# Last layer's attention on one core: the values' products of a step stand ahead of the next scores

## The chip, the cores and the metric

The kernel runs on one core of a Trainium2 chip. The metric is the device time of one execution in microseconds (us). The engines, by the names that the profile gives them, are PE (TensorE, matmul; its weight loads are PEld), DVE (VectorE), ACT (ScalarE), POOL (GpSimd) and SP (SyncE, which issues the transfers). Each runs its own list of instructions in order, and they wait for one another by semaphores.

## The reference

The reference is four transformer layers one after the other on x of 16 sequences x 256 tokens x 128. Each layer is `x = x + attention(layernorm(x)) + ffn(layernorm(x))`, all in float32. The change lies in the last layer's attention, which is this (scale 1/8, 16 heads of 64):

```python
q = (x @ Wq).reshape(N, S, HEADS, HEAD_DIM).transpose(0, 2, 1, 3)   # k, v alike; S = 256
logits = jnp.einsum('nhid,nhjd->nhij', q, k) * scale
causal = 1000000000.0 * (jnp.tril(jnp.ones((S, S))) - 1.0)
attn = jax.nn.softmax(logits + causal[None, None, :, :], axis=-1)
out = jnp.einsum('nhij,nhjd->nhid', attn, v)
return out.transpose(0, 2, 1, 3).reshape(N, S, HEADS * HEAD_DIM) @ Wo + bo
```

Its feed-forward part is one 128x128 matrix and a low-rank pair, which the kernel folds to one matrix (`w_eff`).

## The kernel before

The last layer goes over the tokens in 8 passes of 512 tokens (two sequences), and in each pass over 8 pairs of heads. One pass and one pair are a *group* g; there are N = 64 of them. A group has four *units* (two sequences by two heads), each a causal 256x256 score matrix kept as two blocks: `Q0` (128 queries by 128 keys) and `Q1` (128 queries by 256 keys).

The work of a group is spread over several *steps* s, a pipeline written out by hand. Each engine has the same loop `for s in range(-1, N + 4)` (L2276 PE, L2334 ACT, L2415 DVE, L2466 POOL), and the order in its body is the order in which that engine does the work. In step s:

- PE, in this order: `scores(s-1)` (L2221, L2224), `weighted(s-3)` (L2236, L2240: the values times the softmax weights), `turned(s-2)` for units 0 and 1 (L2249: the weights transposed), `project("q", s)` (L2201 to L2203), `turned` for units 2 and 3, `project("k", s)`, `output(s-3)` (L2261 to L2263, three products with Wo, added up over the pass in one bank), and `values(s+1)` (L2210 to L2212). When s-3 is a pass's first group `output` has one product more (L2256), in every eighth step from s = 11 the pass before is transposed back (L2269), and in s = 6, 14, ... the next pass's x is transposed (L2193), both ahead of `values`.
- DVE: `maxima(s-1)` for the four units (L2389, L2390), the copy of the turned weights for units 0 and 1 (L2399) with a reciprocal between them (L2394), `heads_rest(s-3)` (L2404), the copies for units 2 and 3, another reciprocal.
- ACT: exponentials of units 0 and 1 of s-1 (L2304, L2305), `heads_out(s-3)` (L2310), exponentials of unit 2, the copy of q (L2315), exponentials of unit 3, the copy of k (L2315), in s = 6, 14, ... two copies of the turned x (L2326, L2327), in s = 10, 18, ... the copy of a pass's sum (L2331), and last the copy of the values (`values_out(s+1)`, L2321).
- POOL: the weights' normalisation (L2461). SP: two stores per pass (L2481).

What holds a step's pieces apart, in the names of the code: `scores(g)` waits until ACT has copied k of g (`taken(pe, "k", g)`, L2215). `weighted(g)` waits for the four copies of g's turned weights, for the values and for the heads that were in its bank before:

```python
past(pe, s_te, UNITS * (g + 1))                    # L2229
taken(pe, "v", i * PAIRS + j // 4 * 4 + 3)         # L2230
past(pe, s_or, g)                                  # L2231
```

By L2230 it wants four value tiles at a time, so that `weighted(0)`, `weighted(4)`, `weighted(8)` and so on, in steps 3, 7, 11, ..., 63 (16 of them), each need the tile whose products PE issued last in the step before. `output(g)` waits for DVE's `heads_rest(g)` (L2259), `turned(g, u)` for the weights of POOL and for `maxima(g+1, u)`, which empties the bank it writes. The results of `project`, `values`, `turn` and `turned_back` go through two banks in turn (`ring`, L2180): each waits until the one two before it in the list of L2144 to L2153 has been copied out. In a plain step the list reads q, k, v, so v waits for q; where an x to be turned (t) or a pass turned back (b) stands between k and v, v waits for k.

Of the kernel before, what the change touches and what calls it, by code (L numbers as in the profile page):

```python
# [76 lines left out]
def past(eng, count, n):  # L77

    if n > 0:
        eng.wait_ge(count.s, count.base + n)  # L80


def program(nc, ins, out):
# [3 lines left out]
    with ctx:  # L87
# [2026 lines left out]
        def last_layer():  # L2114

            L = W["l3"]
            N = N16
# [54 lines left out]
            def taken(eng, kind, n):  # L2172

                if kind == "b":
                    past(eng, o_e, n + 1)
                else:
                    past(eng, r_taken, act_rank[item[kind, n]] + 1)

            def pe_(pe):
# [6 lines left out]
                def turn(i):  # L2186
                    to = ring("t", i)
                    if i == 0:
                        pe.wait_ge(ended["next_normed"].s, ended["next_normed"].at(PASSES - 1, 0))
                    else:  # L2190
                        past(pe, ln_x, i + 1)
                    for t in range(4):
                        mm = pe.transpose(to[:, t * 128:(t + 1) * 128], xnc[:, t, :], ident)  # L2193
                    mm.then_inc(r_full.s, 1)

                def project(kind, g):
                    to, n = ring(kind, g), "qk".index(kind)
                    i, j = divmod(g, PAIRS)
                    x, xr, ws = x_hi[i % 2], x_lo[i % 2], slice(j * 128, (j + 1) * 128)
                    past(pe, xs_s, i + 1)  # L2200
                    pe.matmul(to, qk_hi3[:, n, ws], x, start=True, stop=False)  # L2201
                    pe.matmul(to, qk_hi3[:, n, ws], xr, start=False, stop=False)  # L2202
                    pe.matmul(to, qk_lo3[:, n, ws], x, start=False, stop=True).then_inc(r_full.s, 1)  # L2203

                def values(c):
                    to = ring("v", c)
                    i, h, t = values_of(c)
                    ts, ws = slice(t * 128, (t + 1) * 128), slice(h * 512, (h + 1) * 512)
                    past(pe, xs_s, i + 1)
                    pe.matmul(to, x_hi[i % 2][:, ts], wv_hi3[:, ws], start=True, stop=False)  # L2210
                    pe.matmul(to, x_hi[i % 2][:, ts], wv_lo3[:, ws], start=False, stop=False)
                    pe.matmul(to, x_lo[i % 2][:, ts], wv_hi3[:, ws], start=False, stop=True).then_inc(r_full.s, 1)  # L2212

                def scores(g):
                    taken(pe, "k", g)  # L2215
                    for p in range(2):
                        past(pe, s_te, UNITS * (g - 2) + 2 * p + 2)
                        at = p * 256
                        for n in range(2):
                            r = slice(64 * n, 64 * n + 64)  # L2220
                            pe.matmul(PS[2 * p + n][:, Q0], qs[r, at:at + 128], ks[r, at:at + 128], start=True, stop=True, skip_group_check=True)  # L2221
                        for n in range(2):
                            r = slice(64 * n, 64 * n + 64)
                            pe.matmul(PS[2 * p + n][:, Q1], qs[r, at + 128:at + 256], ks[r, at:at + 256], start=True, stop=True,  # L2224
                                      skip_group_check=True).then_inc(s_f.s, 1)

                def weighted(g):
                    i, j = divmod(g, PAIRS)
# [3 lines that stand above are left out]
                    v, at = v_sb[j // 4], j % 4 * 128  # L2232
                    for p in range(2):
                        for n in range(2):
                            r, h = slice(64 * n, 64 * n + 64), slice(at + n * HD, at + (n + 1) * HD)
                            pe.matmul(HEADS_OUT[r, p * 256:(p + 1) * 256], v[:, 2 * p, h], pt[2 * p + n][:, 0:256], start=True, stop=False,  # L2236
                                      skip_group_check=True)
                        for n in range(2):
                            r, h = slice(64 * n, 64 * n + 64), slice(at + n * HD, at + (n + 1) * HD)
                            mm = pe.matmul(HEADS_OUT[r, p * 256 + 128:(p + 1) * 256], v[:, 2 * p + 1, h], pt[2 * p + n][:, 256:384], start=False, stop=True,  # L2240
                                           skip_group_check=True)
                    mm.then_inc(s_pv.s, 1)

                def turned(g, u):
                    past(pe, s_nm, UNITS * g + u + 1)
                    if g + 1 < N:
                        past(pe, s_mx, UNITS * (g + 1) + u + 1)
                    for c, to in ((2, 0), (0, 1), (1, 2)):
                        mm = pe.transpose(PS[u][:, to * 128:(to + 1) * 128], pr[g % 2][u][:, c * 128:(c + 1) * 128], ident)  # L2249
                    mm.then_inc(s_t.s, 1)  # L2250

                def output(g):
                    i, j = divmod(g, PAIRS)
                    if j == 0:
                        past(pe, y_s, i)
                        pe.matmul(ACC[:, :], w_eff, xnT, start=True, stop=False, skip_group_check=True)  # L2256
                    if g == 0:
                        past(pe, w_lo, 1)
                    past(pe, s_or, g + 1)  # L2259
                    ws = slice(j * 128, (j + 1) * 128)  # L2260
                    pe.matmul(ACC[:, :], wout_hi[:, ws], ot_hi[g % 2], start=False, stop=False, skip_group_check=True)  # L2261
                    pe.matmul(ACC[:, :], wout_hi[:, ws], ot_lo[g % 2], start=False, stop=False, skip_group_check=True)
                    pe.matmul(ACC[:, :], wout_lo[:, ws], ot_hi[g % 2], start=False, stop=(j == PAIRS - 1), skip_group_check=True).then_inc(o_f.s, 1)  # L2263

                def turned_back(i):
                    to = ring("b", i)
                    past(pe, y_s, i + 1)
                    for t in range(4):
                        mm = pe.transpose(to[:, t * 128:(t + 1) * 128], yT[:, t * 128:(t + 1) * 128], ident)  # L2269
                    mm.then_inc(r_full.s, 1)  # L2270
# [3 lines left out]
                pe.wait_ge(qk_rest, 4)  # L2274
                pe.wait_ge(weights_rest, 3)
                for s in range(-1, N + 4):  # L2276
                    if 0 <= s - 1 < N:
                        scores(s - 1)
                    if 0 <= s - 3 < N:
                        weighted(s - 3)  # L2280
                    if 0 <= s - 2 < N:
                        turned(s - 2, 0)
                        turned(s - 2, 1)
                    if 0 <= s < N:
                        project("q", s)
                    if 0 <= s - 2 < N:
                        turned(s - 2, 2)
                        turned(s - 2, 3)
                    if 0 <= s < N:
                        project("k", s)  # L2290
                    if 0 <= s - 3 < N:
                        output(s - 3)
                    if s >= 0 and (s + 2) % PAIRS == 0 and s + 2 < N:
                        turn((s + 2) // PAIRS)
                    if s >= 11 and (s - 11) % PAIRS == 0:
                        turned_back((s - 11) // PAIRS)
                    if s + 1 < N:
                        values(s + 1)
# [178 lines left out]
            def sp_(sp):  # L2477
                for i in range(PASSES):
                    past(sp, o_e, i + 1)
                    for n in (4 * i, 4 * i + 2):  # L2480
                        sp.dma_start(out_v[:, n:n + 2, :], x_sb[:, n:n + 2, :]).then_inc(stored, 16)  # L2481

            pe_prog.append(pe_)
            act_prog.append(act_)
            dve_prog.append(dve_)
# [127 lines left out]
```

## Time and profile before

| | |
|---|---|
| median of 3 runs | 1997.01 us (1996.1 to 1997.82) |
| the profiled execution | 1996.68 us |
| its span | 1994.3 us |
| PE busy over the span | 1828.8 us (92%) |
| DVE, ACT, POOL busy | 1413.0 (71%), 1205.5 (60%), 1043.8 us (52%) |
| steps of the last layer with scores, start of the first to start of the last | 1508.02 to 1974.62 us |

How to read it: the profile has one row per instruction with its start and length, or groups of them; PE's lengths overlap, since a matmul starts before the one ahead of it has ended, so that steps are counted from start to start. A row such as `[0.63 <-PE bank L2212]` says that the engine had been idle for 0.63 us, until line 2212 on PE released it. The clock is PE's granted clock, 1.00 being the full one.

### The profile page before, as it was taken

The numbers are of one execution on the slowest core, as the hardware profiler recorded it, in microseconds if no ns is written. First come the engines' busy times: TensorE is split into PE (matmuls) and PEld (weight loads), VectorE is DVE, ScalarE is ACT, GpSimd is POOL, SyncE is SP. The second block draws the span as 40 slices with busy tenths as digits, with TensorE's granted clock in tenths as the row PEclk, the third lists the DMA queues.
The fourth block names the chain that finished last, engine by engine and source line by source line (L and its number), as shares of the span: only waits on it lengthen the run. The fifth ranks groups of instructions, "written<-read, shape, count | busy, mean of one in ns | idle before, by whom it ended". The sixth has DMA issues, their size and how long they took to land.

```text
span 1994.3 us, 40791 instructions
## 1 busy us (share of the span) xinstructions
PE 1828.8 (92%) x13210; PEld 1343.8 (67%) x13210; DVE 1413.0 (71%) x4862; ACT 1205.5 (60%) x3497; POOL 1043.8 (52%) x1489
## 2 busy tenths in 40 slices
PE   5788787559999999999999899999998999999998
PEld 2556565347777777777776666666666777777776
DVE  6999974457777777777776666666665777777776
ACT  3444243247667676676665455555556787777785
POOL 3111345838888888888887311111114555555554
PEclk9888689879999999999999999999999999999999
DMA  6100014530102201021110000000000000000000
GB/s 194 31 1 2 2 24 127 89 96 17 39 10 96 66 17 38 10 41 28 17 37 29 1 1 1 1 1 1 1 1 1 7 2 7 7 7 7 7 2 12
DMA packets 74976, 53.66 MB, mean 27 GB/s; under 512 B 7056, under 2 KB 72976, under 8 KB 73872
## 3 DMA queue, kind: packets, MB, share of 16 engines
q1 hardware_dynamic: 69136, 46.73, 8.4%
q0 software_dynamic: 5632, 4.33, 1.6%
q8 instruction: 109, 1.79, 0.4%
q14 instruction: 99, 0.81, 0.1%
HBM read 40.30 MB, written 10.75 MB: 26 GB/s over the span
## 4 chain that ended last, share of the span: by engine, by line
PE 58%; DVE 11%; ACT 7%; issue 4%; POOL 2%; DMA 0%; POOLq 0%; DVEq 0%; ACTq 0%
PE bank L2249 4%; PE bank L2236 3%; PE bank L1305 3%; PE bank L2224 3%; PE bank L1280 2%; PE bank L1292 2%; PE bank L2221 2%; PE bank L1277 2%; ACT work L1395 2%; ACT work L1396 2%; PE bank L1818 2%; PE bank L1747 2%; PE bank L2201 1%; PE bank L2202 1%; PE bank L2203 1%
## 5 line engine op out<-in xcount | busy, mean ns | idle before, releaser
L2461 POOL TENSOR_TENSOR work<-work 128x128 f32<-128x128 f32 (+1 forms) x512 | 244.3, 508 | 221.0 <-DVE work L2394 221.0
L1615 POOL TENSOR_TENSOR work<-work 128x128 f32<-128x128 f32 (+1 forms) x512 | 246.5, 513 | 84.8 <-DVE work L1532 84.1
L1546 DVE SCALAR_TENSOR_TENSOR work<-bank,w_f 128x512 f32<-128x512 f32 x128 | 88.2, 689 | 105.3 <-PE bank L1328 62.5
L2399 DVE COPY work<-bank 128x384 f32<-128x384 f32 x256 | 133.9, 544 | 17.5 <-PE bank L2249 17.3
L1406 ACT ACTIVATE l_squares_hi<-work 128x512 fp32r<-128x512 f32 x128 | 80.3, 628 | 106.2 <-PE bank L1339 87.8
L1537 DVE COPY work<-bank 128x384 f32<-128x384 f32 x256 | 133.6, 543 | 15.4 <-PE bank L1305 15.4
L2304 ACT ACTIVATE work<-work 128x128 f32<-128x128 f32 x256 | 100.5, 393 | 60.0 <-DVE work L2390 60.0
L1396 ACT ACTIVATE work<-work 128x256 f32<-128x256 f32 x256 | 127.0, 496 | 0.0
L2305 ACT ACTIVATE work<-work 128x256 f32<-128x256 f32 x256 | 126.9, 496 | 0.0
L2093 POOL TENSOR_TENSOR work<-work,minus_half 128x4 f32<-128x4 f32 x8 | 8.4, 1052 | 225.1 <-DVEq L1963 225.1
L1395 ACT ACTIVATE work<-work 128x128 f32<-128x128 f32 x256 | 100.7, 393 | 42.2 <-DVE work L1528 42.2
L2389 DVE CUSTOM_DVE_ANT_0 work<-bank,mask 128x128 f32<-128x128 f32 x256 | 73.4, 287 | 71.9 <-PE bank L2224 71.9
L1305 PE MATMUL bank<-w_const,work 128*128 128x128 f32 x768 | 109.3, 277 | 1.3 <-POOL work L1615 0.2
L323 POOL TENSOR_TENSOR w_l<-qk,w_const 128x304 f32<-128x304 f32 x16 | 12.2, 764 | 185.4 <-ACT qk L427 185.4
L2249 PE MATMUL bank<-w_const,work 128*128 128x128 f32 x768 | 108.1, 277 | 0.1
L2390 DVE CUSTOM_DVE_ANT_0 work<-bank,mask 128x256 f32<-128x256 f32 x256 | 107.3, 419 | 0.0
L1528 DVE CUSTOM_DVE_ANT_0 work<-bank,mask 128x256 f32<-128x256 f32 x256 | 107.2, 419 | 0.0
L1305 PEld LDWEIGHTS bank<-w_const,work 128*128 128x128 f32 x768 | 86.5, 140 | 23.0 <-issue 13.9
L441 ACT ACTIVATE w_l<-bank 76x512 f32<-76x512 f32 x128 | 70.9, 589 | 51.3 <-PE bank L811 51.0
L2249 PEld LDWEIGHTS bank<-w_const,work 128*128 128x128 f32 x768 | 86.6, 140 | 20.3 <-issue 11.0
L1527 DVE CUSTOM_DVE_ANT_0 work<-bank,mask 128x128 f32<-128x128 f32 x256 | 73.1, 286 | 37.0 <-PE bank L1280 37.0
L1624 POOL TENSOR_TENSOR l_squares_lo<-work,l_squares_hi 128x512 fp32r<-128x512 f32 x64 | 81.9, 1279 | 5.0
(416 smaller groups left out, 5927.0 us busy)
## 6 DMA issues: line engine op xcount, KB each, us to landing
w_f<-gates SPq DMA_DIRECT2D x64, 256.0 KB, 5.2
w_l<-in_l SPq DMA_DIRECT2D x1, 3210.5 KB, 14.8
w_l<-in_l SPq DMA_DIRECT2D x2, 1540.0 KB, 7.9
w_f<-in_f SPq DMA_DIRECT2D x1, 3072.0 KB, 14.3
x_sb<-in_x SPq DMA_DIRECT2D x4, 512.0 KB, 5.7
normed_rows<-work SPq DMA_DIRECT2D x1, 2048.0 KB, 9.3
even_experts<-x_sb SPq DMA_DIRECT2D x8, 256.0 KB, 3.6
residual<-x_sb SPq DMA_DIRECT2D x1, 2048.0 KB, 9.7
```

Source lines behind the costliest of these rows:

```text
L1305: mm = pe.transpose(PS[u][:, to * 128:(to + 1) * 128], pr[g % 2][u][:, c * 128:(c + 1) * 128], ident)
L1395: act.activation(w[:, Q0], w[:, Q0], ACT.Exp, scale=-1.0, bias=nmx[:, g % 2, u, 0:1], accum_out=sm[:, g % 2, u, 0:1])
L1396: act.activation(w[:, Q1], w[:, Q1], ACT.Exp, scale=-1.0, bias=nmx[:, g % 2, u, 1:2], accum_out=sm[:, g % 2, u, 1:2]).then_inc(s_ex.s, 1)
L1528: dve.tensor_tensor_reduce(w[:, Q1], PS[u][:, Q1], mask1[:, Q1], -1.0, BIG, ALU.add, ALU.min, nmx[:, g % 2, u, 1:2]).then_inc(s_mx.s, 1)
L1537: dve.tensor_copy(pt[u], PS[u][:, 0:384]).then_inc(s_te.s, 1)
L1615: ins_ = pool.tensor_tensor(w, w, spread(rc[:, g % 2, u, q:q + 1], w.shape[1]), ALU.mult)
L2249: mm = pe.transpose(PS[u][:, to * 128:(to + 1) * 128], pr[g % 2][u][:, c * 128:(c + 1) * 128], ident)
L2304: act.activation(w[:, Q0], w[:, Q0], ACT.Exp, scale=-1.0, bias=nmx[:, g % 2, u, 0:1], accum_out=sm[:, g % 2, u, 0:1])
L2305: act.activation(w[:, Q1], w[:, Q1], ACT.Exp, scale=-1.0, bias=nmx[:, g % 2, u, 1:2], accum_out=sm[:, g % 2, u, 1:2]).then_inc(s_ex.s, 1)
L2390: dve.tensor_tensor_reduce(w[:, Q1], PS[u][:, Q1], mask3[:, Q1], -1.0, BIG, ALU.add, ALU.min, nmx[:, g % 2, u, 1:2]).then_inc(s_mx.s, 1)
L2399: dve.tensor_copy(pt[u], PS[u][:, 0:384]).then_inc(s_te.s, 1)
L2461: ins_ = pool.tensor_tensor(w, w, spread(rc[:, g % 2, u, q:q + 1], w.shape[1]), ALU.mult)
```

## The change

In PE's loop of the last layer the call of `weighted(s - 3)` moves from behind `scores(s - 1)` to ahead of it. Nothing else is touched: each call takes its waits along, and ACT, DVE, POOL and SP have the same instructions in the same order.

```diff
                 for s in range(-1, N + 4):
+                    if 0 <= s - 3 < N:
+                        weighted(s - 3)
                     if 0 <= s - 1 < N:
                         scores(s - 1)
-                    if 0 <= s - 3 < N:
-                        weighted(s - 3)
                     if 0 <= s - 2 < N:
                         turned(s - 2, 0)
                         turned(s - 2, 1)
```

PE at the start of step 23 before the change (`a_turned_out` is the count of DVE's copies L2399, `a_kept_out` that of ACT's copies out of the ring, `l1_down` that of DVE's `heads_rest`, `a_shifted` and `a_key_blocks` the weights of POOL and the maxima of DVE):

```order
L2221 MATMUL bank<-work 128x128 [waits a_turned_out,a_kept_out]
L2221 MATMUL bank<-work 128x128
L2224 MATMUL bank<-work 128x256 x2
L2221 MATMUL bank<-work 128x128 [waits a_turned_out]
L2221 MATMUL bank<-work 128x128
L2224 MATMUL bank<-work 128x256 x2
L2236 MATMUL bank<-work 64x256 [waits l1_down,a_kept_out,a_turned_out]
L2236 MATMUL bank<-work 64x256
L2240 MATMUL bank<-work 64x128 x2
L2236 MATMUL bank<-work 64x256 x2
L2240 MATMUL bank<-work 64x128 x2
L2249 MATMUL bank<-w_const,work 128x128 [waits a_shifted,a_key_blocks]
```

and the same place in the changed kernel:

```order
L2236 MATMUL bank<-work 64x256 [waits l1_down,a_kept_out,a_turned_out]
L2236 MATMUL bank<-work 64x256
L2240 MATMUL bank<-work 64x128 x2
L2236 MATMUL bank<-work 64x256 x2
L2240 MATMUL bank<-work 64x128 x2
L2221 MATMUL bank<-work 128x128 [waits a_turned_out,a_kept_out]
L2221 MATMUL bank<-work 128x128
L2224 MATMUL bank<-work 128x256 x2
L2221 MATMUL bank<-work 128x128 [waits a_turned_out]
L2221 MATMUL bank<-work 128x128
L2224 MATMUL bank<-work 128x256 x2
L2249 MATMUL bank<-w_const,work 128x128 [waits a_shifted,a_key_blocks]
```

The values' eight products (L2236, L2240) now precede the eight of the scores (L2221, L2224), and the wait on `heads_rest`, ring and copies stands at the step's first instruction.

PE at the end of step 22, where the next pass's x is turned, and the first row of step 23, before:

```order
L2193 MATMUL bank<-w_const,work 128x128 [waits a_biased,a_kept_out]
L2193 MATMUL bank<-w_const,work 128x128 x3
L2210 MATMUL bank<-l_wv_hi,l_xn_hi_84 128x512 [waits a_queries_out,a_kept_out]
L2211 MATMUL bank<-l_wv_lo,l_xn_hi_84 128x512
L2212 MATMUL bank<-l_wv_hi,l_xn_lo_86 128x512
L2221 MATMUL bank<-work 128x128 [waits a_turned_out,a_kept_out]
```

and in the changed kernel:

```order
L2193 MATMUL bank<-w_const,work 128x128 [waits a_biased,a_kept_out]
L2193 MATMUL bank<-w_const,work 128x128 x3
L2210 MATMUL bank<-l_wv_hi,l_xn_hi_84 128x512 [waits a_queries_out,a_kept_out]
L2211 MATMUL bank<-l_wv_lo,l_xn_hi_84 128x512
L2212 MATMUL bank<-l_wv_hi,l_xn_lo_86 128x512
L2236 MATMUL bank<-work 64x256 [waits l1_down,a_kept_out,a_turned_out]
```

Behind the last product for a value tile (L2212) there now comes at once the instruction that, in this step, wants this very tile copied by ACT.

## Rows read from the trace of the kernel before

**Rows 1.** the page's head (whole execution)
```profile
span 1994.3 us, 40791 instructions
```

**Rows 2.** busy time by stretch: 51 steps of the last layer (start:end; us, PE, PEld, DVE, ACT, POOL, clock, DMA)
```profile
1530.06:1967.87 437.81, 437.81 (x3376) 333.97 (x3375) 330.62 (x1462) 344.20 (x1201) 237.70 (x485) 1.00 0.02 6
```

**Rows 3.** waits, last layer's steps (who <- whom: us, times, longest)
```profile
DVE work L2389 <- PE bank L2224: 66.2, 54, 2.6
PEld bank L2236 <- issue: 20.2, 61, 0.3
PEld bank L2249 <- issue: 10.4, 61, 0.2
```

**Rows 4.** timeline, step 28, TensorE (start us, length us, engine, line, operation)
```profile
1708.41 0.49 PE L2221 MATMUL bank<-work 64*128 64x128 f32 x4
...
1709.92 0.65 PE L2236 MATMUL bank<-work 128*64 128x256 f32 x4
...
1711.37 0.88 PE L2249 MATMUL bank<-w_const,work 128*128 128x128 f32 x6
...
1712.00 0.48 PE L2201 MATMUL bank<-l_xn_hi,l_qk_hi 128*128 128x512 f32 x1
...
1714.15 0.39 PE L2261 MATMUL bank<-l_heads_hi,l_wout_hi 128*128 128x512 f32 x1
...
1714.84 0.40 PE L2210 MATMUL bank<-l_wv_hi,l_xn_hi 128*128 128x512 f32 x1
...
1715.63 0.49 PE L2221 MATMUL bank<-work 64*128 64x128 f32 x4
```

**Rows 5.** timeline, step 28, VectorE
```profile
1710.48 0.08 DVE L2390 DVE_READ_ACCUMULATOR2_ANT work<- 128x1 f32 x1
...
1711.96 0.56 DVE L2399 COPY work<-bank 128x384 f32<-128x384 f32 x1 [0.28 <-PE bank L2249]
...
1712.96 0.68 DVE L2404 TENSOR_TENSOR l_heads_lo<-bank,l_heads_hi 128x512 fp32r<-128x512 f32 x1
```

**Rows 6.** timeline, step 28, ScalarE
```profile
1710.05 0.40 ACT L2304 ACTIVATE work<-work 128x128 f32<-128x128 f32 x1 [0.93 <-DVE work L2390]
...
1711.82 0.57 ACT L2310 ACTIVATE l_heads_hi<-bank 128x512 fp32r<-128x512 f32 x1
...
1714.53 0.58 ACT L2315 ACTIVATE work<-bank 128x512 f32<-128x512 f32 x1
...
1715.74 0.60 ACT L2321 ACTIVATE work<-bank 128x512 f32<-128x512 f32 x1 [0.63 <-PE bank L2212]
```

**Rows 7.** timeline, step 64, TensorE, the last step with scores
```profile
1974.62 0.49 PE L2221 MATMUL bank<-work 64*128 64x128 f32 x4 [0.17 <-ACT work L2315]
...
1979.90 0.50 PE L2261 MATMUL bank<-l_heads_hi,l_wout_hi 128*128 128x512 f32 x1 [0.79 <-DVE l_heads_lo L2404]
```

**Rows 8.** timeline, steps 6 and 27, TensorE and ScalarE
```profile
1544.48 0.49 PE L2221 MATMUL bank<-work 64*128 64x128 f32 x4
...
1551.55 0.60 ACT L2326 ACTIVATE work<-bank 128x512 f32<-128x512 f32 x1 [0.36 <-PE bank L2193]
...
1552.13 0.49 PE L2221 MATMUL bank<-work 64*128 64x128 f32 x4
...
1552.52 0.60 ACT L2321 ACTIVATE work<-bank 128x512 f32<-128x512 f32 x1
...
1699.90 0.49 PE L2221 MATMUL bank<-work 64*128 64x128 f32 x4
```

**Rows 9.** clock: timeline step 1; two stretches by engine; waits of one
```profile
1513.25 0.51 PE L2210 MATMUL bank<-l_wv_hi,l_xn_hi 128*128 128x512 f32 x1 [2.07 <-ACT work L2315]
1160.00:1200.00 40.00, 37.91 (x225) 27.82 (x227) 27.66 (x93) 21.18 (x50) 6.80 (x5) 1.00 0.00 1
1515.00:1517.00 2.00, 2.00 (x16) 1.64 (x14) 1.47 (x4) 0.98 (x2) 2.00 (x3) 0.50 0.00 0
PE bank L1731 <- DVE work L1967: 0.8, 1, 0.8
```


## The prediction

> **What bounds the kernel now.** First I took the page's head for the span, 1994.3 us [rows 1]; the profiled execution took 1996.68 us, 2.4 us around the span, and lies 0.3 us below the median of 1997.01 us. The change touches only the last layer's steps, so next I asked for the engines' busy time over 51 of them [rows 2]: PE is busy for 437.81 of 437.81 us at clock 1.00, DVE for 330.62 (76%), ACT for 344.20 (79%), POOL for 237.70 (54%). PE bounds this stage, and every moment that PE is made to wait is added. The waits [rows 3] say what slack the others have: DVE waits 66.2 us in 54 pieces, 1.2 us each, for the first score block, and that is about all the slack that DVE has in a step.
>
> Then the timeline of a plain step. PE [rows 4], counted from the start S of its scores at 1708.41: `weighted` at 1.51, `turned` at 2.96, q at 3.59, `output` at 5.74, `values` at 6.43, the next scores at 7.22. So scores take 1.51, `weighted` 1.45, `output` 0.69, `values` 0.79 us, switches included. DVE [rows 5]: the second unit's maxima end at S + 2.15 (1710.56); the first copy of turned weights at 1711.96 has waited 0.28 us for PE; `heads_rest` runs from S + 4.55 to S + 5.23, and `output` on PE, which needs it, starts only at S + 5.74. That is a slack of 0.5 us, and the change spends more. ACT [rows 6]: exponentials from S + 1.64, the copy of the heads from S + 3.41, that of k from S + 6.12 to S + 6.70, the values' copy from 0.11 us after the step's end, for 0.60 us. It is taken behind the scores now, so nobody waits for it.
>
> **The change part by part.** No instruction is added or removed, on PE eight products change places with eight in 62 steps (3 to 64), and no other engine's order changes. What is moved are waits. Let W be the start of `weighted`, now a step's first work; scores start at S = W + 1.45, while their consumers start that much later in the step.
>
> *Plain step, the loop through DVE.* DVE works through maxima, two copies and `heads_rest` in a row. From the start of the scores to `output` this takes 5.28 us in step 64, where PE had nothing else to do and did wait, 0.79 us, for DVE [rows 7]. In it are the same 0.28 us of DVE's wait for PE, which go, since the turned weights for units 0 and 1 are ready before DVE has done the fourth maxima: 5.00. So `output` starts at W + 1.45 + 5.00 = W + 6.45. PE would be there at W + 5.74 plus what `turned` loses: unit 1's transposes wait for maxima that end at W + 3.60, so q starts at about 3.60 + 0.06 + 0.32 = 3.98, 0.39 late; 6.13. PE thus stands 0.32 us at `output`. A product after a wait is 0.11 us longer (0.50 against 0.39 us for L2261) [rows 7, 4]. `output` then takes 0.80, `values` 0.79: the next W is at 8.04, against 7.22. That is +0.82 us, in 37 plain steps: +30.3 us.
>
> *Steps behind which the values' copy is awaited.* There are 16 (W of steps 3, 7, ..., 63), because the tile of L2230 is the one just made. ACT's chain hangs on the scores: k is copied from W + 7.57 to W + 8.15, and only then comes what stands ahead of the values' copy.
> - Steps 6, 14, ..., 54 (7): x turned. The ring makes `values` wait for k's copy, 8.15 + 0.06 = 8.21, and 0.90 later they are done, 9.11. ACT starts the first copy of the turned x at 8.07, the values' copy 0.97 later at the earliest (1551.55 to 1552.52) [rows 8], but not before 9.11 + 0.11 = 9.22; it ends at 9.82, and W is at 9.88. Before: 7.65 (1544.48 to 1552.13) [rows 8]. +2.23 each, +15.6 us.
> - Steps 10, 18, ..., 58 (7): ACT copies the pass's sum first, at 8.07, and the values from about 8.57 to 9.17; W at 9.24 against 7.22: +2.02 each, +14.1 us.
> - Step 62: 8.15 + 0.60 + 0.06 = 8.81, +1.6 us. Step 2, still with scores first: +0.75, the copy's own length past the step's end.
>
> *Steps with a pass's first group* (3, 11, ..., 59; 8 of them): a product more hides the wait at `output`, but between k and `values` stands the transpose, so `values` wait for k's copy, 8.21; + 0.90 = 9.11 against 8.51 (1699.90 to 1708.41) [rows 4, 8]: +0.60 each, +4.8 us.
>
> *The end.* Scores of step 64 start 1.45 us later, and from them hangs the chain to the last store; step 63 has no `values` to hide behind, 0.5. Together +1.9 us.
>
> Sum: 30.3 + 15.6 + 14.1 + 1.6 + 0.75 + 4.8 + 1.9 = 69 us. 1996.7 + 69 = 2066 us.
>
> *What the trace does not show.* The order `weighted`, then scores, stands nowhere in it. Changing the shape of the product costs an idle moment: 20.2/61 = 0.33 us ahead of L2236, behind scores, and 10.4/61 = 0.17 ahead of L2249, behind `weighted` [rows 3]. There are three such changes in a step before and after. If the new one behind `weighted` costs 0.33 and not 0.17, that is 0.16 in 62 steps, +10 us; if all new pairs cost the lesser, -10. I take no difference, since the kinds are the same. The 0.28 us of DVE's idle time may stay: +10 us over 37 steps. A wait might cost no 0.11 us: 37 x 0.11 and 15 x 0.11, -6 us.
>
> On that last term there is a rule. In step 64 the whole group L2261 started only when DVE released it, and its first product was the longer one. The Trainium skill (TensorE: Matmul & The Clock Gate, "Architectural detail: the array is 16× 32×32, not 1× 128×128") says that PE can pull weight loads ahead of running products. By this rule a load behind a wait would be hidden, and the sum would be 63; by the row it is 69, and I keep the row, for here the waiting instruction's own load waits too.
>
> **The rivals.**
> 1. *Only the loop through DVE costs, the values' copy does not.* It would need ACT to be far ahead. For it: ACT idles 0.63 us before each values' copy [rows 6], and that copy is not on PE's path now. Against it: the same rows put k's copy at S + 6.12, and S is later. Time: 0.82 in 37 + 14 + 1 steps, 0.60 in 8, 2.7 for both ends = 50 us, 2047 us.
> 2. *The clock falls.* For it: after PE had stood 2.07 us (with little work in the microseconds before) the clock was 0.50 between 1515 and 1517 us [rows 9]. Against it: between 1160 and 1200 us PE stood up to 0.8 us at a time and was busy for 37.91 of 40 us, at clock 1.00. After the change PE stands up to 1.2 us in 14 steps and is busy in about 88%, between these two. If each of the 14 long waits brought 2 us at 0.50, that would be 1 us of work lost each: +14 to +28 us, 2080 to 2094 us; in every step +50 us or more.
> The Trainium skill (same page, "What's actually happening") states that the throttled state is the default and that activity lifts it; both stretches agree with this rule, and by it any wait is a risk, though it does not decide here.
> 3. *Not slower.* One mechanism: DVE's `heads_rest` would have to be done before PE comes to `output`. With scores 1.45 us later that needs its chain to take under 4.3 us from the scores (5.74 - 1.45), where a plain step has 5.23 [rows 4, 5] and step 64 had 5.28 to PE's start; and the values' copy would have to be done at the step's end, where it now starts 0.11 us behind it. What it would gain is that the heads' copy can start 1.5 us sooner and that scores wait no longer for k: with PE busy all the time [rows 2] that is at most 1 or 2 us, 1995 to 1997 us.
>
> **How the numbers follow.** Forecast, both loops as worked out, 2066 us (its own range 2052 to 2080): 0.73. Rival 1: 0.11. Rival 2: 0.12. Rival 3: 0.04. The range reaches from rival 1's time to the forecast with both unknown costs at their upper end (2066 + 20), which takes in the milder half of rival 2: 2046 to 2086. What a measurement of this kernel can tell from no change is about 0.2%, 4 us. Only rival 3 is not slower: faster 0.01, same 0.03, slower 0.96.
>
> **What would show it.** In the profile after: PE busy below 92% in these steps with waits of PE on L2404 at L2261 in most steps, 0.2 to 0.5 us each; steps of 8.0 us against 7.22; W in every fourth step released by ACT L2321, and `values` of steps 6, 11, 14, ... by ACT L2315; DVE's wait before L2389 still there, since DVE now waits for PE and PE for DVE in turn; the clock at 1.00. It would be wrong if plain steps stay under 7.5 us (the loop through DVE is shorter than I take it), if steps 6 and 10 grow by less than 1 us (ACT is ahead), or if the clock of these slices falls below 0.95.

## The result and the profile after

| | before | after |
|---|---|---|
| median | 1996.55 us (1994.61 to 1997.82, 4 runs) | 2063.84 us (2059.34 to 2065.42, 4 runs) |
| ratio, 95% interval | | 1.0334 (1.0316 to 1.0353) |
| span of the profiled execution | 1994.3 us | 2061.4 us |
| first scores of the last layer to the end of the span | 486.3 us | 552.0 us |

The change costs 67 us by the medians. In the profiled executions 65.7 us of it lie in the last layer, the only part whose instructions moved; the other 1.4 us lie ahead of it and are scatter (last section). The page's head and PE's busy time, answering to [rows 1]:

```profile
span 2061.4 us, 40791 instructions
...
PE 1863.6 (90%) x13210; PEld 1342.5 (65%) x13210; DVE 1408.5 (68%) x4862; ACT 1201.7 (58%) x3497; POOL 1048.4 (51%) x1489
```

The busy time from the first product of step 4 to that of step 63 (start:end; us; PE, PEld, DVE, ACT, POOL; clock; DMA), which answers to [rows 2]:

```profile
1532.45:2033.06 500.61, 470.27 (x3376) 331.37 (x3375) 325.48 (x1462) 340.59 (x1202) 242.20 (x487) 1.00 0.02 5
```

By this row PE was never idle there before; now it is for 30 of 500.6 us, and the clock is still 1.00. DVE, ACT and POOL have the same work in a longer time. The waits in these steps (who <- whom: us, times, longest), answering to [rows 3]:

```profile
DVE work L2389 <- PE bank L2224: 134.9, 59, 3.7
...
PEld bank L2249 <- issue: 46.4, 118, 0.5
...
PEld bank L2236 <- issue: 35.3, 59, 1.6
...
PEld bank L2261 <- DVE l_heads_lo L2404: 24.5, 55, 0.5
...
PE bank L2236 <- issue: 13.4, 14, 1.2
...
PE bank L2249 <- DVE work L2390: 9.8, 59, 0.2
```

The wait at the output, L2261 for DVE's `heads_rest`, was not there before: 55 times, 0.45 us each. Ahead of L2249 there are now 118 gaps instead of 61, since unit 0 and then unit 1 wait for their maxima. DVE's idle time before the scores has doubled, from 66 to 135 us: DVE waits for PE and then PE for DVE, in one loop. The 14 long gaps ahead of L2236 are put down to "issue", that is to nothing that the profile shows, but see step 6 below.

A plain step, number 29, on PE (start us, length us, engine, line), answering to [rows 4]:

```profile
1744.36 0.65 PE L2236 MATMUL bank<-work 128*64 128x256 f32 x4
...
1745.82 0.49 PE L2221 MATMUL bank<-work 64*128 64x128 f32 x4
...
1747.56 1.08 PE L2249 MATMUL bank<-w_const,work 128*128 128x128 f32 x6 [0.17 <-DVE work L2390]
...
1748.39 0.51 PE L2201 MATMUL bank<-l_xn_hi,l_qk_hi 128*128 128x512 f32 x1
...
1750.73 0.50 PE L2261 MATMUL bank<-l_heads_hi,l_wout_hi 128*128 128x512 f32 x1
...
1751.54 0.40 PE L2210 MATMUL bank<-l_wv_hi,l_xn_hi 128*128 128x512 f32 x1
...
1752.32 0.65 PE L2236 MATMUL bank<-work 128*64 128x256 f32 x4
```

and on DVE, answering to [rows 5]:

```profile
1747.33 0.08 DVE L2390 DVE_READ_ACCUMULATOR2_ANT work<- 128x1 f32 x1
...
1749.00 0.55 DVE L2399 COPY work<-bank 128x384 f32<-128x384 f32 x1
...
1750.00 0.68 DVE L2404 TENSOR_TENSOR l_heads_lo<-bank,l_heads_hi 128x512 fp32r<-128x512 f32 x1
```

From W at 1744.36: scores at 1.46, `turned` at 3.20 behind the first maxima's end at 3.05, q at 4.03, `output` at 6.37, `values` at 7.18, the next W at 7.96. The copy at 1749.00 no longer has a wait ahead of it, and follows the fourth maxima by nothing. From scores to `output` it is 4.91 us. The weight load of L2261 stood idle for 0.45 us, but PE lost less than that: its last product before (L2203) started at 1750.33, and where nothing waits the next one follows 0.23 us behind (1713.92 to 1714.15 in the step of [rows 4]), at 1750.56. The wait set `output` back by 0.17 us, and its first product is 0.11 us longer: 0.28 us in all.

Step 6, where a pass's x is turned, ACT and PE, answering to [rows 8]:

```profile
1556.41 0.59 ACT L2326 ACTIVATE work<-bank 128x512 f32<-128x512 f32 x1
...
1556.57 0.50 PE L2210 MATMUL bank<-l_wv_hi,l_xn_hi 128*128 128x512 f32 x1 [0.44 <-ACT work L2315]
...
1557.57 0.60 ACT L2321 ACTIVATE work<-bank 128x512 f32<-128x512 f32 x1
...
1558.27 0.65 PE L2236 MATMUL bank<-work 128*64 128x256 f32 x4 [0.73 <-issue]
```

W starts at 1558.27, 0.10 us behind the end of the values' copy at 1558.17: that copy is what PE waited for, whatever the row names. `values` itself starts at 1556.57, when k's copy is done. And step 10, where the pass's sum is copied first:

```profile
1590.17 0.59 ACT L2331 ACTIVATE work<-bank 128x512 f32<-128x512 f32 x1
...
1590.65 0.59 ACT L2321 ACTIVATE work<-bank 128x512 f32<-128x512 f32 x1
...
1591.34 0.65 PE L2236 MATMUL bank<-work 128*64 128x256 f32 x4 [1.19 <-issue]
```

The copy ends at 1591.24 and W is at 1591.34.

### The profile page after: what moved, and what is told of

Same layout as the page of the kernel before. It is cut to its first block, busy times and chain, and to the rows that moved or that the text cites. A ratio compares the mean times of both kernels' runs of the same rounds, so it can differ in the third digit from the quotient of the medians.

```text
span 2061.4 us, 40791 instructions
## 1 busy us (share of the span) xinstructions
PE 1863.6 (90%) x13210; PEld 1342.5 (65%) x13210; DVE 1408.5 (68%) x4862; ACT 1201.7 (58%) x3497; POOL 1048.4 (51%) x1489
## 4 chain that ended last, share of the span: by engine, by line
PE 57%; DVE 11%; ACT 7%; issue 6%; POOL 2%; DMA 0%; POOLq 0%; DVEq 0%; ACTq 0%
PE bank L2249 4%; PE bank L1305 3%; PE bank L2236 3%; PE bank L1292 2%; PE bank L1280 2%; PE bank L1277 2%; PE bank L1818 2%; PE bank L1747 1%; PE bank L2224 1%; PE bank L1337 1%; PE bank L1338 1%; PE bank L1339 1%; PE bank L2240 1%; PE bank L1326 1%; PE bank L2201 1%
## 5 line engine op out<-in xcount | busy, mean ns | idle before, releaser
L2399 DVE COPY work<-bank 128x384 f32<-128x384 f32 x256 | 133.7, 544 | 1.9 <-PE bank L2249 1.9
L2249 PE MATMUL bank<-w_const,work 128*128 128x128 f32 x768 | 118.5, 277 | 13.0 <-DVE work L2390 10.6
L2249 PEld LDWEIGHTS bank<-w_const,work 128*128 128x128 f32 x768 | 85.3, 140 | 58.7 <-issue 49.1
L1305 PE MATMUL bank<-w_const,work 128*128 128x128 f32 x768 | 109.1, 277 | 1.1
L2390 DVE CUSTOM_DVE_ANT_0 work<-bank,mask 128x256 f32<-128x256 f32 x256 | 107.5, 420 | 0.0
L2236 PE MATMUL bank<-work 128*64 128x256 f32 x512 | 80.7, 391 | 15.1 <-issue 14.2
```

The costliest lines, as they stand in the source:

```text
L2390: dve.tensor_tensor_reduce(w[:, Q1], PS[u][:, Q1], mask3[:, Q1], -1.0, BIG, ALU.add, ALU.min, nmx[:, g % 2, u, 1:2]).then_inc(s_mx.s, 1)
L2399: dve.tensor_copy(pt[u], PS[u][:, 0:384]).then_inc(s_te.s, 1)
```

## The experiments

All change the last layer alone, except e7, and all compute the whole reference. Lengths of steps are medians from a step's first product to the next one's, in us; in e8, e9 and e10, where a wait stands inside `weighted`, the table counts from scores to scores, so that this wait falls to the step before it (from first product to first product steps 10 and 11 take 7.96 and 9.22 in e8, 7.43 and 8.88 in e9, 7.26 and 8.96 in e10). In e3, e4 and e6, which mix both orders, "plain" leaves out steps 7, 15, ...: they take 7.22, 8.20 and 7.21 us; "layer" is the time from the first scores to the end of the span, over that of the kernel before (486.3 us), from one profiled execution each; "ratio" is that of the timed runs, each to the runs of the kernel before on the same chip beside it (their medians were 1995.2 to 1999.4 us).

| kernel | plain | 6, 14, ... | 10, 18, ... | 11, 19, ... | layer | median us | ratio (95%) |
|---|---|---|---|---|---|---|---|
| before | 7.22 | 7.65 | 7.22 | 8.51 | 0 | 1996.55 | 1 |
| after | 7.96 | 9.90 | 9.21 | 9.10 | +65.7 | 2063.84 | 1.0334 (1.0316, 1.0353) |
| e1 | 7.67 | 9.41 | 8.72 | 8.95 | +47.0 | 2044.35 | 1.0233 (1.0214, 1.0252) |
| e2 | 7.96 | 9.88 | 9.21 | 9.09 | +65.1 | 2059.83 | 1.0320 (1.0302, 1.0338) |
| e3 | 7.96 | 9.08 | 8.20 | 8.52 | +41.2 | 2038.59 | 1.0213 (1.0195, 1.0231) |
| e4 | 7.22 | 8.74 | 8.01 | 9.09 | +27.5 | 2021.91 | 1.0125 (1.0108, 1.0141) |
| e5 | 7.42 | 9.41 | 8.72 | 8.72 | +35.5 | 2036.67 | 1.0205 (1.0179, 1.0231) |
| e6 | 7.42 | 8.62 | 7.72 | 8.52 | +18.7 | 2016.14 | 1.0093 (1.0064, 1.0121) |
| e8 | 7.96 | 9.09 | 8.08 | 9.09 | +50.0 | 2047.55 | 1.0240 (1.0208, 1.0271) |
| e9 | 7.42 | 8.61 | 7.60 | 8.72 | +18.9 | 2015.72 | 1.0082 (1.0050, 1.0113) |
| e10 | 7.26 | 8.61 | 7.60 | 8.61 | +11.9 | 2007.43 | 1.0055 (1.0037, 1.0073) |

**e1: the heads earlier on ACT and DVE** (the edits here and below are shortened: the conditions of the calls are left out).

```diff
# ACT, against the changed kernel
+heads_out(s - 3)
 exps(s - 1, 0)
 exps(s - 1, 1)
-heads_out(s - 3)
# DVE
 maxima(s - 1, 0..3)
+heads_rest(s - 3)
 turned_out(s - 2, 0); sums(s - 1, 0); turned_out(s - 2, 1)
-heads_rest(s - 3)
```

> The changed order, and in the last layer ACT copies the heads ahead of all exponentials of a step (before: behind two of them) and DVE's heads_rest stands directly behind the four maxima (before: behind two copies more). Theory (the output waits for DVE's heads_rest because the loop weighted, scores, maxima, copies, heads_rest, output is 6.37 us long and PE comes after 6.13): that wait goes, what is left of a plain step is the 0.39 us for which the turned weights wait for maxima, so 7.6 us instead of 7.96; the k copy on ACT ends 0.57 us sooner, so steps 6, 10 and 62 go to 9.3, 8.7 and 8.2 us. In sum 43 us over the kernel before, about 2040 us. Rival (the time lies in the new order of the products itself, in changes of shape, and the waits only sit where the time would go anyway): plain steps stay at 7.9 to 8.0 us, 2060 us or more.

The output's wait is gone from the trace, and plain steps take 7.67 us (expected 7.6). The wait for DVE's `heads_rest` was worth 0.3 us a step, as the 0.17 and 0.11 us above. With the earlier copies on ACT 18.7 us of the layer come back; 47 us over the kernel before are left, where 43 were expected.

**e2: q ahead of the turned weights.**

```diff
 weighted(s - 3); scores(s - 1)
+project("q", s)
 turned(s - 2, 0); turned(s - 2, 1)
-project("q", s)
```

> The changed order, and on PE the projection of q ahead of the turned weights of units 0 and 1. Theory: the wait of the turned weights for the maxima goes (10 us of PE waits in the profile), but PE then only comes sooner to the output, where it stands until DVE's heads_rest anyway: plain steps stay at 7.9 to 8.0 us, the wait at the output grows from 0.45 to about 0.8 us, time 2060 to 2066 us. Rival (every wait of PE is paid by itself): 0.2 to 0.4 us less in each of 50 steps, 2045 to 2053 us.

The waits in e2's steps:

```profile
PEld bank L2261 <- DVE l_heads_lo L2404: 38.0, 58, 0.7
...
PE bank L2261 <- DVE l_heads_lo L2404: 14.1, 51, 0.3
```

Nothing is gained per step, 7.96 as before: the wait of L2249 for maxima has gone, that at the output has grown from 24.5 us in 55 pieces to 38.0 in 58 (0.66 us each, expected 0.8). A wait that is removed ahead of a later wait in the same loop is only moved.

**e3 and e4: the two costs apart.**

```diff
-if 0 <= s - 3 < N:
+if 0 <= s - 3 < N and s % 4 != 3:      # e3; e4 has s % 4 == 3
     weighted(s - 3)
 if 0 <= s - 1 < N:
     scores(s - 1)
+if 0 <= s - 3 < N and not (s % 4 != 3):
+    weighted(s - 3)
```

> Weighted ahead of scores only where s % 4 is not 3; in the 16 steps 3, 7, ..., 63, where weighted needs the value tile that was made last, scores stand first as before. Theory (two separate costs, the loop through DVE in every step and the wait for the copy of the values in these 16): plain steps stay at 7.96, steps 7, 15, ... at 7.2, step 11, 19, ... at 8.5, step 6 goes to about 9.1, step 10 to 8.2 (k's copy): 42 us over before, about 2038 us. Rival (the copy of the values is only the visible end of ACT being late by the later scores, and would be waited for one piece later): steps 6 and 10 stay at 9.9 and 9.2, 2055 to 2064 us.

> The opposite: weighted ahead of scores only in the 16 steps where s % 4 is 3, everywhere else as before. Theory: step 6 becomes 8.7 (copy of the values behind two copies of the turned x), steps 2 and 10 8.0, steps 7, 15, ... 7.96, steps 11, 19, ... 9.1, all else 7.22: 24 us over before, about 2021 us. With e3 the two costs add up to 66 us, that is to the whole change. Rival (the steps with the value copy cost nothing of their own once the loop through DVE is at rest in the steps between): 6 to 10 us over before, under 2008 us.

Both came out at the expected times, 2038.6 us for 2038 and 2021.9 for 2021, and the layer's 41.2 and 27.5 us add up to 68.7, against 65.7 for both together. About 2 of the 3 us are known too: where a step of the new order is followed by one of the old, scores stand first and wait for k's copy, so that e4's steps 7, 15, ..., 63 took 8.20 us where I had 7.96.

**e5: e1 and e2 together.**

> The changed order with both edits of e1 and e2: q's projection ahead of the turned weights of units 0 and 1, the heads' copy first on ACT, heads_rest directly behind the maxima on DVE. Theory: nothing in a plain step waits any more, so it goes back to 7.2 or 7.3 us; only the waits for the copy of the values are left: step 6 9.3, step 10 8.7, step 62 8.2. In sum 27 us over before, about 2024 us. q's projection, worth nothing to 4 us by itself in e2, is worth 15 to 20 us here, since the output wait that it ran into is gone. Rival (the weighted-scores order costs by itself): plain steps at 7.6 or more, 2040 us or more.

q's move, worth 0.6 us of the layer in e2, is worth 11.5 us here (47.0 to 35.5; expected were 15 to 20). But the time missed the expectation by 13 us. Of these 8.5 us lie in the layer (35.5 against 27): plain steps stopped at 7.42, not 7.22, which is 7.4 us in 37 of them, and steps 11, 19, ... at 8.72. The rest lies ahead of the layer or between executions.

**e6: e5 with the old order in every fourth step.**

> As e5, but the steps with s % 4 = 3 keep the order of before on PE, ACT and DVE (46 steps have weighted first). Theory: both costs are gone; plain steps 7.22, step 6 8.5 and step 10 7.6 for k's copy, 1.5 at the end: 11 us over before, about 2008 us. Rival (something else than these waits is in the 67 us): more than 2016 us.

Again 7.42 in the plain steps, and 2016.14 us where 2008 were expected; that is the rival's figure. The waits for the values' copy are gone, and 0.2 us a step is not explained by the first two loops.

**e7: the same swap in the second layer alone.**

```diff
# second layer, against the kernel before
+weighted(s - 3)
 scores(s - 1)
-weighted(s - 3)
```

> The kernel before with the same swap in the second layer alone, whose steps have the same pieces up to the output and then 2.8 us more of PE work (the experts' products): 10.0 us a step against 7.22, so its engines have more idle time in a step. Theory (what counts is the way from scores to output within a step, 4.91 us behind DVE against 5.74 - 1.45 on PE, and the last-made value tile): it costs nearly the same as in the last layer, 0.75 in each of 62 steps and 0.8 more in 16 of them, about 55 us, 2052 us. Rival (a step with more slack of DVE and ACT absorbs it): under 20 us, 2000 to 2017 us.

Measured: 2058.74 us against 1995.19, ratio 1.0317 (1.0291 to 1.0344), 63 us where I had 55. Steps without extras went from 10.00 to 10.73 us. The waits in its steps show the same two places (L1316 is the output there, L1292 `weighted`; before the change the output's wait came to 3.1 us in 7 pieces):

```profile
PEld bank L1305 <- issue: 39.2, 100, 0.5
...
PEld bank L1292 <- issue: 28.5, 51, 1.1
...
PEld bank L1316 <- DVE l_heads_lo L1552: 18.1, 39, 0.7
...
PE bank L1292 <- issue: 9.5, 13, 0.7
```

A step that is 2.8 us longer, with more slack on DVE and ACT in total, pays the same. Here slack counts between the two ends of the loop, not in the step.

**e8: finer waits.**

```diff
 # weighted(g), against the changed kernel
-past(pe, s_te, UNITS * (g + 1))
-taken(pe, "v", i * PAIRS + j // 4 * 4 + 3)
+past(pe, s_te, UNITS * g + 2)
+taken(pe, "v", i * PAIRS + j // 4 * 4 + 2)
 past(pe, s_or, g)
+# p == 1: past(pe, s_te, UNITS * (g + 1)) ahead of L2236's products
+# p == 1: taken(pe, "v", ... + 3) ahead of L2240's
```

(The last two lines are told in short: both waits stand in the second round of the loop over p.)

> The changed order with finer waits: weighted's first half waits only for the first two copies of turned weights and the first three value tiles, its second half for the other two copies, its last four products alone for the fourth tile. Theory: the last products stand 0.9 us behind W, so the copy of the last tile, which costs 0.8 to 1.2 us in the 16 steps, is all but hidden: step 6 from 9.90 to 9.1, step 10 from 9.21 to about 8.3, step 62 to 8.0; plain steps stay at 7.96, since their wait is the one at the output. 14 to 15 us less than the changed kernel, about 2049 us. Rival (ACT is late by itself and PE meets it one wait later): less than 5 us gained, 2058 us or more.

2047.55 us (expected 2049), plain steps unchanged, steps 6 and 10 down by 0.8 and 1.1 us: the values' copy is hidden behind the first products of `weighted`, wholly in steps 6, 14, ..., and but for 0.13 us in steps 10, 18, ..., where `weighted`'s last products still wait for it:

```profile
1920.94 0.20 PEld L2244 LDWEIGHTS bank<-work 128*64 128x64 f32 x4 [0.36 <-ACT work L2325]
```

(L2244 and L2325 of this kernel are L2240 and L2321 of the changed one.)

**e9: e5 with the waits of e8.**

> e5 (q ahead of turned, heads early) with the finer waits of e8. In e5 and e6 a plain step took 7.42 us, not 7.22, and PE stood 0.36 us at the first product of weighted for DVE's fourth copy L2399: a second loop through DVE, weighted, scores, maxima, heads_rest, four copies, weighted. Theory: with only two copies needed at W this wait goes and plain steps take 7.22 us; step 6 8.5, step 10 about 7.6, 62 7.3: about 12 us over before, 2008 us, with weighted ahead of scores in all steps. Rival (a plain step's 0.2 us are the price of the new order of the products on PE): plain steps stay at 7.4, 2014 us or more.

Plain steps stayed at 7.42 with only two copies needed at W, and 2015.72 us are the rival's figure again: the fourth copy was not what they waited for, and the second theory fell. In e9's trace (DVE, PE's weight loads; L2253 is L2249, L2403 is L2399 in this kernel's numbering, L2394 is L2390):

```profile
1750.44 0.08 DVE L2394 DVE_READ_ACCUMULATOR2_ANT work<- 128x1 f32 x1
...
1750.64 0.31 PEld L2253 LDWEIGHTS bank<-w_const,work 128*128 128x128 f32 x3 [0.17 <-issue]
...
1753.23 0.20 PEld L2238 LDWEIGHTS bank<-work 128*64 128x64 f32 x4 [0.36 <-DVE work L2403]
```

Unit 3's transposes start at 1750.64, 0.12 us behind the end of its maxima (1750.52), as unit 0's did 0.15 us behind theirs in the changed kernel.

**e10: e9 with unit 3's transposes behind k.**

```diff
 turned(s - 2, 2)
-turned(s - 2, 3)
 project("k", s)
+turned(s - 2, 3)
```

> e9 with the turned weights of unit 3 behind the projection of k instead of ahead of it. e9 did not bring plain steps under 7.43 us, so the fourth copy was not what they lost 0.2 us to. In its trace the transposes of unit 3 start at 1750.64, 0.12 us behind the end of the fourth maxima (1750.52), with a gap of 0.17 us ahead of them. Theory, third form: this wait for the maxima of unit 3 and the restart behind it are the 0.2 us; behind k it is met, plain steps take 7.22 us, steps 11, 19, ... 8.5, and the layer takes about 10 us more than in the kernel before, against 19 in e9: about 2007 us. Rival (the new order on PE costs 0.2 us by itself, by changes of shape): plain steps stay at 7.4, 2014 us or more.

Plain steps 7.26 us, 2007.43 us (10 runs): the third form holds to 0.04 us a step. What is left can be read from its waits (L2210 is `values`, L2320 the copy of k, L2326 that of the values, L2244 `weighted`'s last products):

```profile
PE bank L2210 <- ACT work L2320: 4.7, 7, 0.7
...
PEld bank L2244 <- ACT work L2326: 4.0, 7, 0.6
```

In steps 6, 14, ... `values` wait for k's copy; in steps 10, 18, ... `weighted` waits for the values' copy, behind that of the pass's sum. And there is a row that would mislead:

```profile
PEld bank L2238 <- DVE work L2404: 16.7, 46, 0.4
```

Such a row stood in e5 and e6 too, and in the expectation of e9 I had read it as a wait of 0.36 us. It is the pause that PE's weight loads make when products of another shape follow; the changed kernel has it too, with the releaser "issue" and 0.36 us long ahead of L2236 in plain steps. Here it bears DVE's name (L2404 is in e10 the copy that is L2399 elsewhere): in e9 DVE's last copy ended at 1753.04, inside the pause from 1752.87 to 1753.23.

Such pauses also answer the rival that the new order costs by its changes of shape. In the kernel before they were 0.36 us ahead of the scores, 0.33 ahead of `weighted` and 0.17 ahead of the turned weights. A step of e10 has the same three, in another order; 0.35 to 0.37 us ahead of `weighted`, and

```profile
1751.10 0.30 PEld L2221 LDWEIGHTS bank<-work 64*128 64x128 f32 x4 [0.17 <-issue]
...
1752.61 0.19 PEld L2201 LDWEIGHTS bank<-l_xn_hi,l_qk_hi 128*128 128x128 f32 x1 [0.33 <-issue]
```

None of the kernels beats the one before. By its busy time PE had no idle moment there to give back [rows 2].

## Why the prediction was right

It named 2066 us; measured were 2063.84 us. By its own steps:

| step of the prediction | predicted | measured | steps |
|---|---|---|---|
| plain step | 8.04 | 7.96 | 37 |
| 6, 14, ..., 54: copy of the values behind two copies | 9.88 | 9.90 | 7 |
| 10, 18, ..., 58: behind the sum's copy | 9.24 | 9.21 | 7 |
| 11, 19, ..., 59: `values` wait for k's copy | 9.11 | 9.10 | 7 |
| 62 | 8.81 | 8.76 | 1 |

The loop through DVE at the output is shown by e1 (without it 0.3 us less a step) and by e2 (another wait in the loop is free). The copy of the values is shown as a cost of its own by e3, e4 and e8. The one term that was off is the plain step's, 0.08 us too long: scores to `output` took 4.91 us, not 5.00, because the first copy now starts together with the short row that ends the maxima (L2390, 0.09 us at 1749.00) instead of behind it. So `output` came at 6.37 and not 6.45, PE would have been there at 6.20 and not 6.13, and it was set back by 0.17 us where the prediction had 0.32. Over 37 steps the 0.08 us are 3.0 us, about the whole miss in the layer (69 us forecast, 65.7 measured).

The added 0.11 us at a product behind a wait was right (L2261: 0.50 us again). The total alone does not show it, since 69 us with it and 63 without are about equally far from 65.7; but with 4.91 us in the loop the sum is 66 with it and 60 without. The rule of the Trainium skill (TensorE: Matmul & The Clock Gate, "Architectural detail: the array is 16× 32×32, not 1× 128×128") on weight loads pulled ahead gave the 63 us. No load was pulled ahead of the wait here: the weight load of L2261 is what the waits above show waiting, 24.5 us in 55 pieces.

The largest doubt of the prediction, up to 10 us either way for pauses at the new changes of shape, came to nothing: the three pauses have the same lengths as before (e10). Two readings in it were too rough. DVE's 66.2 us of waits were not about all of its slack: it was busy for 330.62 of 437.81 us, so idle for 107. And PE was to be busy for about 88% of these steps, below 92% in any case; it was busy for 94%. Of the 62.8 us by which these steps grew only 30 show as idle, for the row of a product reaches into the wait behind it: L2203 of step 29 ends at 1750.72, and L2261 starts at 1750.73.

The rivals: the values' copy does cost (rival 1 had 2047 us); the clock stayed at 1.00 although PE stood up to 1.2 us at a time and was busy for 94% (rival 2); PE did reach the output before DVE (rival 3). Three things the prediction did not see, since nothing in its sum hung on them: that besides unit 1, whose wait on maxima it had, units 0 and 3 wait on theirs too, and that such waits lie hidden under the output's wait and come out once that is removed (e5, e9, e10); that the trace would name "issue" and not ACT for the waits on the values' copy; and that steps of mixed order wait for k's copy (e4).

What stays open: the last 0.04 us of a plain step in e10, 7.26 against 7.22. The 11.9 us of the layer that are left in e10 are, counted from scores to scores, 6.7 us in steps 6, 14, ... (about 1.0 in each of 7; `values` wait for k's copy), 2.7 in steps 10, 18, ... (0.4 in each of 7; `weighted` waits for the values' copy), 1.7 in the plain steps and 0.7 in steps 11, 19, ...; the first and last steps together give 0.1. These two waits stand in e10's trace, but no experiment removed either by itself.

## What to carry to other kernels

When PE is full, moving a block of its work ahead of the block that feeds the other engines shortens their time by that block's length, here 1.45 us, and what counts is the way from the feeding block to the next place where PE needs their result, not the idle time per step: write down both ways, in us, before moving. Look at the waits that travel with the block as well: a block that needs what was issued last in the step before pays the whole latency of the copy, unless only its last products wait for it (e8: 16 us back for a few lines). And remove waits from the end of a loop backwards: e2's move gained nothing until e1's had taken away the wait behind it (e5).

## What the runs showed of the hardware that was not expected

The part ahead of the last layer has the same instructions in all kernels but e7, and yet the last layer's first scores started between 1504.96 (e2) and 1516.20 us (e1). The difference is there by the second layer's first scores, 422.4 and 431.7 us. The busy time of the first 200 us (columns as above) in e2:

```profile
0.00:200.00 200.00, 149.42 (x1358) 99.37 (x1358) 171.81 (x486) 91.34 (x167) 45.33 (x55) 0.90 0.19 57
```

and in e1:

```profile
0.00:200.00 200.00, 154.22 (x1328) 102.16 (x1328) 169.55 (x476) 89.24 (x161) 45.40 (x55) 0.85 0.19 57
```

The granted clock, as a mean over these 200 us, was 0.90 in the one and 0.85 in the other, on the same list of instructions. Over the eleven executions with the same part ahead, those with 0.88 started the last layer between 1506.69 and 1511.80 us, those with 0.85 between 1510.52 and 1516.20: a lower clock goes with a later start, though not strictly, and why it differs no run shows. This scatter, some 10 us between executions, is as large as some of the differences that the argument rests on, so the single profiles were compared within the last layer, where the clock was 1.00 (from 1540 to 1980 us) and lengths of equal steps agree to 0.05 us.
